# A prefetch hint for the closing branch of the loops over periods, on four engines

### Which function is being tuned?

```python
def spmm(h):
    return jax.ops.segment_sum(adj_val[:, None] * h[adj_col], adj_row, num_segments=N)
h = E
acc = E
for _ in range(LAYERS):                      # 2
    h = _l2norm(spmm(h))
    acc = acc + h
graph_item_embs = acc / (LAYERS + 1)
hidden = graph_item_embs[items]
seq_hidden = jnp.take_along_axis(hidden, alias_inputs[..., None], axis=1)
...
sess_emb = jnp.sum(beta * seq_hidden, axis=1)
select = W_K * _l2norm(sess_emb)
scores = select @ _l2norm(graph_item_embs).T
```

### Which lines change?

A loop made with `eng.Fori(a, b)` runs on one engine and ends in a compare and branch back to its first instruction. The change makes the same loops with `nc.Fori(a, b, engines=(eng.engine,), hint_back_edge=True)`. The loop's bounds and body stay; each iteration begins with one more instruction, a hint that names the closing branch as likely taken. It is done for the loops over periods of SyncE (two), TensorE, ScalarE, and VectorE (three). GpSimd's loop and the loops that finish the quads stay as they were.

```diff
-            with sp.Fori(1, PERIODS) as i:
+            with nc.Fori(1, PERIODS, engines=(sp.engine,), hint_back_edge=True) as i:
                 sp.wait_ge(sorted_groups, i + 1)
...
             reset_quads(sp)
-            with sp.Fori(1, PERIODS) as i:
+            with nc.Fori(1, PERIODS, engines=(sp.engine,), hint_back_edge=True) as i:
                 ready = ready_quads(sp, i)
...
                 period(layer, 0, first=True)
-                with pe.Fori(1, PERIODS - 1) as i:
+                with nc.Fori(1, PERIODS - 1, engines=(pe.engine,), hint_back_edge=True) as i:
                     period(layer, i)
...
-                with act.Fori(1, PERIODS - 1) as i:
+                with nc.Fori(1, PERIODS - 1, engines=(act.engine,), hint_back_edge=True) as i:
                     period(layer, i)
...
-                    with dve.Fori(1, PERIODS - 1) as i:
+                    with nc.Fori(1, PERIODS - 1, engines=(dve.engine,), hint_back_edge=True) as i:
                         period(layer, i)
...
-                    with dve.Fori(1, 1 + CPERIODS) as i:
+                    with nc.Fori(1, 1 + CPERIODS, engines=(dve.engine,), hint_back_edge=True) as i:
                         period(layer, i, item_base=c0)
...
-                    with dve.Fori(1 + CPERIODS, PERIODS - 1) as i:
+                    with nc.Fori(1 + CPERIODS, PERIODS - 1, engines=(dve.engine,), hint_back_edge=True) as i:
                         period(layer, i)
```

### Where does the old version spend its time?

One profiled execution on the slowest core, in us unless ns is written; L12 is line 12 of the kernel. 1 busy time (PEld: TensorE's weight loads), 2 busy tenths in 40 slices (PEclk: granted clock), 3 DMA queues, 4 the chain that ended last, 5 costly groups with the idle time before them and its releaser, 6 DMA issues.

```text
span 3363.8 us, 104672 instructions
## 1 busy us (share of the span) xinstructions
PE 2730.2 (81%) x36959; PEld 2310.6 (69%) x36960; DVE 2173.9 (65%) x7090; ACT 1657.8 (49%) x3593; POOL 2061.1 (61%) x2040
## 2 busy tenths in 40 slices
PE   5888888888888888896888888888888888935667
PEld 4777777777777777784677777777777777724334
DVE  5787777777777777773466666666655555634545
ACT  1454545455444455452365555555555555622444
POOL 6776666566656566663776665665665656627750
PEclk7899999899988899997798999999999999965778
DMA  7321111111111111114222222222222222239995
GB/s 134 62 55 43 45 43 48 42 45 47 44 42 46 42 45 48 44 49 122 54 66 63 56 56 59 58 56 62 60 58 56 57 61 60 59 56 96 140 156 192
DMA packets 201799, 220.92 MB, mean 66 GB/s; under 512 B 103896, under 2 KB 155186, under 8 KB 201234
## 3 DMA queue, kind: packets, MB, share of 16 engines
q0 software_dynamic: 68224, 146.21, 21.5%
q1 hardware_dynamic: 133010, 67.11, 7.2%
HBM read 168.30 MB, written 44.87 MB: 63 GB/s over the span
## 4 chain that ended last, share of the span: by engine, by line
PE 46%; DVE 16%; issue 15%; POOL 9%; ACT 6%; DVEq 4%; DMA 3%; SPq 0%; POOLq 0%; ACTq 0%
PE py L723 15%; PE win L735 7%; PE win L702 7%; POOL arena L620 6%; PE py L735 6%; DVE stages L1330 5%; PE pt L764 4%; ACT arena L1023 3%; DVE arena L1308 3%; POOL gnat L620 3%; PE pm L712 2%; DVE temps L1372 2%; PE py L702 1%; DMA gnat<-gm_scratch,cidx 1%; DVEq L1330 1%
## 5 line engine op out<-in xcount | busy, mean ns | idle before, releaser
L620 POOL DMA_INDIRECT arena<-in_L_rec_E,idx_ring x916 | 987.5, 1078 | 534.1 <-ACT idx_ring L1003 269.2
L620 POOL DMA_INDIRECT arena<-h_scratch,idx_ring x916 | 880.0, 961 | 531.3 <-issue 306.8
L1330 DVE TENSOR_SCALAR stages<-arena,stages 128x128 f32<-128x128 f32 x2700 | 774.5, 362 | 496.6 <-PE py L735 245.4
L723 PE MATMUL py<-gnat,arena 128*32 128x128 f32 x21600 | 780.4, 284 | 85.5 <-ACT arena L1023 68.0
L723 PEld LDWEIGHTS py<-gnat,arena 128*32 128x32 f32 x21600 | 566.6, 113 | 195.2 <-ACT arena L1023 130.8
L1010 ACT ACTIVATE arena<-pm,stages 128x512 f16<-128x512 f32 (+1 forms) x756 | 485.0, 642 | 325.0 <-PE pm L712 289.6
L1308 DVE TENSOR_SCALAR arena<-arena 128x128 f32<-128x128 f32 x1840 | 497.7, 355 | 194.9 <-issue 130.0
L702 PE MATMUL win<-arena 128*128 128x128 f32 (+1 forms) x3088 | 462.5, 307 | 172.1 <-issue 112.2
L735 PE MATMUL win<-stages 128*128 128x128 f32 x3600 | 551.6, 295 | 58.4 <-DVE stages L1330 58.3
L1017 ACT COPY stages<-py 128x512 f32<-128x512 f32 (+1 forms) x756 | 408.6, 541 | 324.9 <-PE py L723 251.0
L735 PEld LDWEIGHTS win<-stages 128*128 128x128 f32 x3600 | 454.1, 196 | 165.0 <-DVE stages L1330 98.9
(11 more groups left out here) (213 smaller groups left out, 2296.9 us busy)
## 6 DMA issues: line engine op xcount, KB each, us to landing
scores<-stages SPq DMA_DIRECT2D x24, 768.0 KB, 21.4
arena<-in_L_rec_E,idx_ring POOLq DMA_INDIRECT x916
arena<-h_scratch,idx_ring POOLq DMA_INDIRECT x916
gm_scratch<-temps SPq DMA_DIRECT2D x48, 256.0 KB, 2.4
h_scratch<-temps SPq DMA_DIRECT2D x24, 256.0 KB
small<-in_L_rec_E SPq DMA_DIRECT2D x24, 256.0 KB
scores<-arena SPq DMA_DIRECT2D x8, 768.0 KB, 3.3
arena<-gm_scratch,cidx POOLq DMA_INDIRECT x100, 12.0
```

The source lines that it names most:

```text
L620: nc.gpsimd.indirect_dma_start(dst, None, src, bass.IndirectOffsetOnAxis(ap=index, axis=0)).then_inc(s, 16)
L723: last = mm(brow_ps[at, c * D:(c + 1) * D], oh[:, c * P + j * TILE:c * P + (j + 1) * TILE], gnat_b[:, min(b % CH * LANES + j, BLK - 1), :] ...
L1330: v.tensor_scalar(bsel[:, u % 2, c, :], iota, brow[:, at], bval[:, at], ALU.is_equal, ALU.mult).then_inc(bsel_ready, 1)
```

### How long did it take before?

| | before |
|---|---|
| time, median of 3 runs | 3388.57 us (3384.68 to 3390.84) |
| the profiled execution's own time | 3365.72 us |
| its span | 3363.8 us |
| TensorE busy with matmuls | 2730.2 us, 81% |
| VectorE | 2173.9 us, 65% |
| ScalarE | 1657.8 us, 49% |
| GpSimd | 2061.1 us, 61% |
| chain that ended last | PE 46%, DVE 16%, issue 15%, POOL 9%, ACT 6%, DVEq 4% |
| mean granted clock of TensorE | 0.892 |

### What was predicted before the run?

It took TensorE as busiest in the period loops, alternating with VectorE at the chain's end, with holes at 30 taken branches. Savings of 42 + 64 - 3, about 103 us (3.0%), gave 3286 us, range 3245 to 3370.

### What happened to the run time?

New time over old: 0.9585, so faster.

| | before | after |
|---|---|---|
| time, median | 3389.7 us (3384.68 to 3401.74) | 3250.58 us (3247.54 to 3254.79) |
| ratio | | 0.9585, 95% interval 0.9557 to 0.9614 |
| profiled execution's span | 3363.8 us | 3245.8 us |
| TensorE busy | 2730.2 us | 2681.4 us |

What follows compares the result with a forecast made beforehand.

Steps and rivals of the forecast that it cites:

- its sum: Loops over periods: 42 us first layer plus 64 us second, less 3 us for hints and later waits; about 103 us.
- The reading of the hole: Start of a period: only the taken branch shows a hole, TensorE 3.20 or about 4.0 us, VectorE 3.68 us.
- The feared case: Conditional quads' taken branches lose the hint before the closing branch: nothing saved, hints paid, about 3393 us; no separate chance given.
- The second layer's term: Second layer's 15 taken branches: TensorE's hole and part of its slow matmuls, about 4.3 us each, 64 us.
- half of 1.7 us: Second layer, 16 matmuls behind TensorE's hole: about half of their 1.7 us slowness comes back at each taken branch.
- The first layer's term: First layer's 15 taken branches: 2.8 us each, between VectorE's 2.4 us and TensorE's up to 3.2 us; 42 us.

### Why was the prediction right, and where its sum was short?

**The main cause.** At each of the 30 taken closing branches TensorE stood still, 3.0 to 3.6 us in the first layer and 3.8 to 4.6 us in the second, and then ran its next matmuls at a reduced clock at all but three of them. The hint at the top of the iteration takes most of both away. With the hint on TensorE's loops alone the kernel took 3260.64 us against 3380.19 us before, ratio 0.9637; with it on all four engines the ratio was 0.9585. The traces before and after differ in no other instruction than the hints, so the other way of building the loop isn't the cause. Nor is the added instruction: where TensorE met the hint only 0.2 us ahead of its branch, in the first layer of a loop built by hand, the branch still took 3.4 to 3.9 us and the hole behind it 3.1 to 3.7 us, and that kernel, in which the other stalled branches have no hint, measured 3380.87 us, ratio 0.9992. The counts of instruction packets say the same: with the hint on TensorE one queue carries 335 packets instead of 363, with the hint on VectorE another carries 96 instead of 202, and with the late hint both are as before. The times of the packets show the wait: at each of the 30 taken branches of before, a packet of q8, the queue whose count follows TensorE's hint, begins 0.9 to 1.6 us after the branch does, and the branch ends 1.35 to 1.52 us after that packet has ended. In the first layer three packets of q8 begin within 6 us of a taken branch before, and two with the hint, where the branch is over after 0.5 us. What a packet holds isn't in the trace; that it brings the first instructions of the body is how this document reads these times. On entering the loop, where no branch is taken, TensorE has no hole, against 3.18 us on a taken branch.

**The reading of the hole was right.** The prediction compared three ways into a new period (entering the loop, leaving it, and the taken branch), found the hole only at the taken one, and put it on the path. All of that held, and so did the direction: 103 us forecast (3286 us), 139 us measured (3250.58 us). What fell short is a size, told below.

**The hint survives the conditional blocks on TensorE.** The feared case was that other branches in the body drop the hint, with 3393 us. It did not happen there: none of its 30 holes kept its length (3.0 to 4.6 us before, 0.1 to 1.4 us after). On VectorE 6 of the 14 holes of the second layer shrank only from between 4.6 and 5.0 us to between 3.6 and 3.9 us. All 6 lie in the loop of periods 1 to 10, and follow the periods in which VectorE skips the conditional blocks (415 instructions instead of 446); behind the three periods that run them the hole is 2.0 to 2.1 us. In VectorE's other loops the skipped blocks do no harm, so what sets these 6 apart is open.

**The second layer's term was right: 64 us predicted for 15 branches, 62 us measured** over 14 periods. Its parts were not. The hole shrank to 1.3 us and not to the 0.5 us assumed, so it gave 41 us over the 14 periods (2.9 us each, predicted 3.5), while the slow matmuls gave 21.3 us (1.5 us each) and not half of 1.7 us. That the sum came out is luck: one part was too large by about what the other was too small.

**The first layer's term was the one mis-sized: 42 us predicted, 67 us measured.** The prediction took 2.8 us a branch, between VectorE's 2.4 us and TensorE's 3.2 us, as if the engine with the smaller gain held the other back, and gave nothing for the clock. In fact TensorE set the time. Its idle time fell by 41 us (2.9 us a period) and its matmuls by 26.2 us (1.9 us a period), together the 4.8 us measured. The trace of before held both: after a hole of 3.18 us 16 matmuls took 3.26 us instead of 2.05 us, and VectorE stood another 4.26 us waiting for TensorE a little later, so its own longer hole was mostly slack.

**VectorE's hint is worth something in the first layer, and hardly anything in the second.** Alone it made the kernel 0.5% faster (3363.57 us). Added to TensorE's it takes the kernel from 3260.64 us to 3237.43 us, and in the profiled executions the first layer's 14 periods from 1111 us to 1094 us and the second layer's from 994 us to 992.5 us. Of the first layer's 17 us, 6 us are faster matmuls and 11 us less idle time of TensorE, both more than the 0.3 us by which VectorE is the later engine at the branch. In the one period followed closely VectorE's delay lengthens a wait of TensorE from 1.52 us to 2.29 us, and 24 matmuls behind it take 1.50 us instead of 0.86 us. How 0.3 us at the branch grow to that was not followed. In the second layer VectorE's longer holes seem to cost nothing: behind the one of 3.87 us it stands another 0.81 us for TensorE.

**The hints on ScalarE and SyncE do nothing that shows, since these engines had no hole.** Without them the ratio was 0.9567, with them 0.9585, with overlapping intervals. In the kernel before, ScalarE's next register instruction began 0.22 to 0.27 us after its closing branch began and SyncE's 0.17 to 0.21 us, where TensorE's took 3.4 to 4.0 us. Their bodies are shorter: 173 to 217 instructions an iteration on ScalarE and 16 to 34 on SyncE, against 385 to 467 on VectorE and 1054 to 1152 on TensorE. Whether the length decides was not tried.

**What the sum left out on the other side.** From the last taken branch of the second layer to the end the profiled executions took 539 us before and 553 us after, which takes back 14 us of the 129 us gained in the two layers' periods (another 3 us were gained ahead of the first taken branch). The cause was not settled. It isn't likely to be the hints: with them on TensorE and VectorE alone the same stretch took 542 us, with TensorE's alone 542 us, with VectorE's alone 543 us. The remaining difference, 118 us by the profiles and 139 us by the medians, comes from the kernel before, whose profiled execution (3365.72 us) was 24 us below its median, where the one after was 3 us below. Executions of the kernel before differ so much among themselves: of 17, the longest took 3395.53 us with a mean granted clock of 0.884, the shortest 3358.6 us with 0.895.

### What carries over to other kernels?

If an engine stands before the first instruction of every iteration, for nothing that the profile shows, and doesn't on entering the loop, suspect the closing branch, as here (3.18 us against none on TensorE), and try its hint at the top of the body, on the engine that sets the time first. ScalarE and SyncE had no such hole here (0.17 to 0.27 us from the branch to the next register instruction), and hints on them gained nothing that shows. Price such a hole by the engine that others wait for soon after, and add the slow matmuls behind it, which were a third of the gain here. After building it, count the hints in the trace: in the loop built by hand 98 of the 130 expected ones were missing.

### What did the runs show of the hardware?

- After a hole of 3.0 to 4.6 us TensorE's clock was mostly down. In the 8 us from the end of a hole of 4.51 us on the granted clock was 0.62, a mean over records that are all either 0.5 or 1.0 (79 of each in the trace before), and 16 matmuls took 3.78 us; behind one of 1.37 us it was 1.00, and they took 2.05 us. The hole's length alone doesn't decide: behind the holes of 3.0 to 3.6 us of the first layer 16 matmuls took between 2.05 and 3.68 us from branch to branch. With the hint they still took 3.0 to 3.3 us at 4 of the 15 branches of the second layer; at each of the 4 TensorE had also stood 0.7 us and 1.4 us in the 5 us before the hole, as it had at a fifth, where they took 2.05 us. In the second-layer period of the earlier trace rows the granted clock was 0.56 over the 3.49 us behind the hole, and 1.00 over the 1.79 us at 2003.46 us.
- A taken closing branch of TensorE, with 1054 to 1152 instructions an iteration, lasted 3.3 to 4.0 us, and 0.4 to 0.5 us with the hint, in both layers; one of ScalarE, with 173 to 217, lasted 0.05 to 0.06 us without a hint. TensorE's hint came 65 to 81 us ahead of the branch; 0.2 us ahead the branch still lasted 3.4 to 3.9 us.
- The changed kernel, with 130 instructions more, moved 134 packets and 1.32 MB less over its instruction queues (q8 335 against 363, q14 96 against 202). What a packet holds, the trace doesn't tell.
- A hint that turns out wrong, at the loop's end, can cost: on leaving the first layer's loop VectorE stood 3.3 us with its hint at the top of the body and 1.2 us without. It didn't show in the time, since TensorE took 365 us from the last taken branch of the first layer to the first of the second with the hints and without. On leaving VectorE's two loops of the second layer it was 0.45 us and 0.35 us more, and TensorE's branch that isn't taken lasted 0.10 us instead of 0.09 us.
- With the hint, TensorE's rest was 0.1 to 0.3 us in the first layer and 1.2 to 1.4 us in the second. Why they differ was not tried.
